# Activation tables of ScalarE loaded by explicit instructions in a transformer layer

**Trace summary.** How to read it: one execution, slowest core, us unless ns; L and a number is a source line. 1 busy time by engine, 2 the same in 40 slices (tenths; PEclk the granted TensorE clock), 3 DMA queues, 4 the chain that set the end, 5 groups by cost and what they waited for, 6 DMA issues and landing times.

```text
span 350.2 us, 6056 instructions
## 1 busy us (share of the span) xinstructions
PE 304.9 (87%) x2132; PEld 280.7 (80%) x2132; DVE 303.7 (87%) x560; ACT 188.1 (54%) x455; POOL 112.1 (32%) x83
## 2 busy tenths in 40 slices
PE   1686379696999799999999899999998999999886
PEld 0585269695999689898999689988997889989774
DVE  4889969999689996999789978998799978996952
ACT  3745319485353557546463556655472756744721
POOL 0666924338118040232146130414063212312000
PEclk9989859899899999999999999999999999999999
DMA  8924130121000000000000000000000000000000
GB/s 234 328 82 123 60 120 1 62 84 38 0 2 1 0 2 29 4 3 1 0 0 0 0 0 30 0 0 0 0 0 0 0 0 30 0 0 0 2 0 30
DMA packets 12478, 11.06 MB, mean 32 GB/s; under 512 B 432, under 2 KB 11184, under 8 KB 12464
## 3 DMA queue, kind: packets, MB, share of 16 engines
q1 hardware_dynamic: 12464, 10.88, 10.3%
HBM read 9.83 MB, written 1.05 MB: 31 GB/s over the span
## 4 chain that ended last, share of the span: by engine, by line
DVE 54%; PE 30%; issue 10%; ACT 2%; DMA 1%; SPq 1%; DVEq 0%
DVE p L567 13%; PE banks L737 8%; PE banks L739 7%; PE banks L738 7%; DVE rot L542 7%; DVE rot L541 6%; DVE qt L543 6%; PE banks L828 3%; DVE pt_lo L573 3%; DVE ot_lo L584 2%; DVE hid L614 2%; DVE mag L604 2%; DVE neg_max L558 2%; DMA stage<-in_L_ffn_w_gate_dram 1%; DVE hid L590 1%
## 5 line engine op out<-in xcount | busy, mean ns | idle before, releaser
L294 POOL TENSOR_TENSOR qt<-qt,rot 128x512 f32<-128x512 f32 x32 | 41.6, 1302 | 115.5 <-DVE qt L543 115.5
L567 DVE TENSOR_SCALAR p<-p,row_inv 128x128 f32<-128x128 f32 (+1 forms) x128 | 59.4, 534 | 0.6
L374 ACT CAST pt_hi<-banks 128x512 fp32r<-128x512 f32 x48 | 27.1, 591 | 48.1 <-PE banks L828 48.1
L737 PE MATMUL banks<-xt_hi,wq_hi 128*128 128x256 f32 x128 | 38.4, 300 | 7.6 <-DVE hid L590 5.4
L828 PE MATMUL banks<-ident,p 128*128 128x128 f32 x192 | 28.9, 284 | 15.9 <-DVE p L567 9.4
L573 DVE TENSOR_TENSOR pt_lo<-banks,pt_hi 128x512 fp32r<-128x512 f32 x48 | 31.7, 684 | 11.9 <-ACT pt_hi L374 11.8
L828 PEld LDWEIGHTS banks<-ident,p 128*128 128x128 f32 x192 | 22.4, 145 | 20.2 <-DVE p L567 10.0
L367 ACT ACTIVATE p<-banks,neg_max 128x256 f32<-128x256 f32 x64 | 29.5, 482 | 14.7 <-DVE neg_max L558 14.7
L738 PE MATMUL banks<-xt_lo,wq_hi 128*128 128x256 f32 x128 | 37.3, 291 | 0.0
L739 PE MATMUL banks<-xt_hi,wq_lo 128*128 128x256 f32 x128 | 37.3, 291 | 0.0
L737 PE MATMUL banks<-wo_hi,ot_hi 128*128 128x256 f32 x128 | 36.5, 285 | 0.0
(11 more groups left out here) (114 smaller groups left out, 929.1 us busy)
## 6 DMA issues: line engine op xcount, KB each, us to landing
wd<-in_L_attn_w_aq_dram SPq DMA_DIRECT2D x4, 512.0 KB, 6.1
stage<-in_L_attn_w_ao_dram SPq DMA_DIRECT2D x3, 512.0 KB, 3.5
x_sb<-in_L_attn_x_dram SPq DMA_DIRECT2D x4, 256.0 KB, 5.3
stage<-in_L_ffn_w_gate_dram SPq DMA_DIRECT2D x2, 512.0 KB, 4.5
wd<-in_L_ffn_w_down_dram SPq DMA_DIRECT2D x1, 1024.0 KB, 4.8
out_dram<-x_sb SPq DMA_DIRECT2D x4, 256.0 KB, 2.1
wd<-in_L_attn_w_ak_dram SPq DMA_DIRECT2D x1, 512.0 KB, 4.3
p<-in_L_ffn_w_up_dram SPq DMA_DIRECT2D x1, 512.0 KB, 6.1
```

The source lines that it names most:

```text
L294: pool.tensor_tensor(target, target, rot[:, i], ALU.add).then_inc(rope_done, 1)
L374: act.copy(pt_hi[:, j], tp[(5 * g + j) % 2].rearrange("p (h q) -> p h q", h=H)).then_inc(pt_hi_ready, 1)
L567: last = dve.tensor_scalar(p[:, h], p[:, h], row_inv[:, t, h:h + 1], None, ALU.mult)
L737: pe.matmul(out, left_hi, right_hi, start=start, stop=False, skip_group_check=shared)
```

**Starting point.**

| | before |
|---|---|
| time, median of 3 runs | 353.49 us |
| lowest and highest | 353.31 to 355.46 us |
| span of the profiled execution, first to last instruction | 350.2 us |
| TensorE busy | 304.9 us (87%) |
| VectorE busy | 303.7 us (87%) |
| ScalarE busy | 188.1 us (54%) |
| GpSimd busy | 112.1 us (32%) |
| chain that ended last: VectorE, TensorE, ScalarE | 54%, 30%, 2% |
| mean granted TensorE clock | 0.971 |

**Reference program.**

```python
xn = _layernorm(x, axis=-1)
x = x + attn(xn, w_aq, w_ak, w_av, w_ao) + ffn(xn, w_gate, w_up, w_down)

# attn
q = jnp.einsum('bim,ghmd->bghid', x, w_aq)
k = jnp.einsum('bim,gmd->bgid', x, w_ak)
v = jnp.einsum('bim,gmd->bgid', x, w_av)
q = _rope(q)
k = _rope(k)
s = jnp.einsum('bghid,bgjd->bghij', q * qk_mult, k * qk_mult)
s = s - INF_APPROX * mask
p = jax.nn.softmax(s, axis=-1)
o = jnp.einsum('bghij,bgjd->bghid', p, v)
r = jnp.einsum('bghid,ghdm->bim', o, w_ao)

# ffn
h = jax.nn.silu(jnp.einsum('bsh,hi->bsi', x, w_gate)) * jnp.einsum('bsh,hi->bsi', x, w_up)
h_sparse = _sparsify_2to4(h)
return jnp.einsum('bsi,ih->bsh', h_sparse, w_down)
```

**Modification.** Every table load is written by hand and stands right behind the last use of the table before it. Casts and copies, waits for data, and the magnitudes (Abs) now lie between the load and the first activation that needs it. In the first batch the load for the second square root stands ahead of the magnitudes.

```diff
+            def table_of(name):
+                act.preload_act_table_set(name)
+
             def first_batch():
                 xt_high(0)
                 for k in (GATE0_W, UP0_W, V_W, Q1_W, Q2_W, O0_W):
                     split_hi(k)
                 silu(0, 0, (0, 1))
+                table_of("exp_and_others")
                 exponentials(0)
                 split_hi(UP1_W)
                 values_high(0)
                 split_hi(Q3_W)
                 p_high(0, 0)
                 exponentials(1)
+                table_of("silu_and_others")
                 split_hi(GATE1_W)
                 rest_of_batch(0)
 
...
                 queries_high(it, 0)
                 p_high(before, 3)
                 exponentials(it * G)
+                table_of("silu_and_others")
                 heads_high(before, 3)
                 silu(it, 0, (0, 1))
+                table_of("exp_and_others")
                 queries_high(it, 1)
                 values_high(it)
                 p_high(it * G, 0, (0, 1))
                 exponentials(it * G + 1, (0,))
                 p_high(it * G, 0, (2,))
                 exponentials(it * G + 1, (1,))
+                table_of("silu_and_others")
                 rest_of_batch(it)
 
             def rest_of_batch(it):
                 first = isinstance(it, int)
                 heads_high(it * G, 0)
                 silu(it, 0, (2, 3))
+                table_of("sqrt_and_others" if first else "exp_and_others")
                 if first:
                     piece_split(act, UP1_W)
                 magnitudes(it, 0)
                 if first:
                     root(1)
+                    table_of("exp_and_others")
                     keys_high(0)
                 else:
                     queries_high(it, 2)
...
                 exponentials(it * G + 2, (1,))
+                table_of("silu_and_others")
                 p_high(it * G + 1, 1, (2,))
...
                 silu(it, 1, (2, 3))
+                table_of("exp_and_others")
                 if first:
                     piece_split(act, O2_W)
                 magnitudes(it, 1)
 
+            table_of("sqrt_and_others")
             root(0)
+            table_of("silu_and_others")
             split_hi(K_W)
             split_hi(Q0_W)
             first_batch()
```

**Estimate beforehand.** The prediction took the kernel as bound by turns of VectorE (54% of the chain) and TensorE (30%). Only the tail's -0.49 us counted: 353.49 - 0.49 = 353.0 us, range 351.7 to 354.6 us.

**Outcome.** Run time went up by 1.2%.

The changed kernel takes 356.8 us (median of 8 runs, 355.81 to 357.68) against 352.63 us for the kernel before in the same comparison (8 runs). The ratio is 1.0119, with a 95% interval from 1.0088 to 1.0149: the change makes the kernel slower by about 4.2 us. The forecast was 353.0 us, with a range up to 354.6 us, so this is a miss.

A forecast was written before the change was run, and what follows sets the result against it.

The forecast's parts named there:

- The step that failed: Inside a batch: earlier loads change nothing, since VectorE takes the consumers in program order, behind the eight divisions.
- The tail: After the last batch: magnitudes +0.79 us, load gone ahead of the last exponentials -1.28 us, together -0.49 us.
- The batch ends: Magnitudes and two casts of p come 0.79 us later; VectorE's 0.83 us of slack absorbs it, three times.
- The start: A load delays the first weight cast by about 0.9 us, but the chain starts at a later transfer: 0.
- The way to a slower kernel that was named: Neither 0.79 us at three batch boundaries nor the start's 0.9 us absorbed: 356.3 us; slower by over 1%: chance 0.05.

**Why the prediction was wrong.**

The prediction was 353.0 us, in a range up to 354.6 us: no gain or loss inside the batches, late casts absorbed at the batch ends, nothing at the start, and 0.49 us won in the tail. The kernel takes 356.8 us against 352.63 us.

- **The step that failed: that an earlier or later load inside a batch changes nothing, because VectorE takes its work in program order.** The prediction looked only at who consumes the exponentials and gating values. Two other things hang on ScalarE's order in the first batch: its casts that give the high parts of the output weights, and behind them GpSimd's subtractions that give the low parts, which slow VectorE down when they meet the wrong instruction. The early exponential table let one cast come 0.8 us sooner, and the subtraction behind it held one masked product for 2.57 us instead of 0.42 us; the group of four went from 1.43 to 3.58 us. The early gating table delayed the next cast, and the subtraction behind it fell whole on the first of eight divisions, which took 7.13 instead of 5.74 us together. This is the main cause: 3.5 of the 4.7 us between the two profiles. It is shown. With one more wait on GpSimd in the changed kernel, and no load moved, the first group went from 3.58 to 1.43 us. With that wait and the gating table's load put back behind the cast, both groups took their old 1.43 and 5.74 us, and the kernel took 352.58 us, a ratio of 0.9998. With such a wait added to the kernel before, so that a subtraction met the divisions, these took 7.18 us and the kernel 354.25 us, against 351.95 us without it. With just these two loads of 26 put back, the kernel took 352.08 us, against 351.64 us for the kernel before beside it.
- **The tail, forecast at -0.49 us, measured +0.55 us.** The forecast added 0.79 us for magnitudes that come late behind the early load, and took off 1.28 us for the load that no longer stands ahead of the last exponentials. The 0.79 us was right (0.82 us), and the last exponentials did start about 0.6 us earlier relative to the work before them. What was wrong is which of the two the end hangs on. In the kernel before VectorE was idle for just 0.17 us between the comparison of the magnitudes and the last divisions, so the saved load could give little more than that; it gave 0.27 us, and 0.82 - 0.27 = 0.55. The chain of waits named the load because it ended those 0.17 us. With the loads at the batch ends and in the tail back in their old place, the stretch from the third group's divisions to the last ones was again 18.03 us long instead of 18.57 us.
- **The batch ends, forecast at 0: right.** The loop's period is 76.73 us in both kernels. Of 0.83 us of slack ahead of VectorE's third subtraction of p 0.15 us was left.
- **The start, forecast at 0: not contradicted, and not shown either.** With that load alone put back the kernel took 356.57 us against 356.8 us, over four runs, which can't resolve the 0.58 us by which the two profiles differ ahead of the products. Where these come from stays open; the landing of a weight varied by 2 us between profiles, with and without the early load.
- **The way to a slower kernel that was named** (casts of p not absorbed at three batch ends, 2.4 us, and 0.9 us at the start: 356.3 us) comes close in size by luck. The delays at the batch ends were absorbed, and the loss arose inside the first batch.

VectorE's four masked products read two operands from SBUF, and the divisions read and write SBUF alone; the subtractions and maxima that read PSUM kept their 0.68 and 1.21 us beside the same GpSimd instruction in the kernel before. The Trainium skill, on the page "SBUF — State Buffer", section "Who interferes with whom", says that a VectorE instruction with two SBUF inputs contends with a GpSimd instruction that reads SBUF, that one in a mode that uses both ports contends with GpSimd too, and that whichever starts first holds the shared pair for its whole length. By that rule the fourth product, begun just behind GpSimd's 73.54 us, has to wait until about 76.03 us; it ended at about 76.3 us, and the trace agrees. The first division, begun 0.1 us behind the other subtraction, ended at about 86.05 us, just behind that subtraction's end at 85.97 us. No row names the mode in which the divisions ran.

**What to carry to other kernels.**

Before an instruction is moved on an engine off the critical path, list all that hangs on its neighbours in program order, and ask at what time the third engine will then run and which instructions of the critical one it will meet. A load hoisted into idle time saves nothing unless its old place ended a wait on the path, and how much it can save is the slack to the next bound, here 0.27 us, not its duration of 1.28 us. Where two engines disturb each other, a wait that keeps the helper off the sensitive instructions can help: one wait on GpSimd took the masked products back from 3.58 to 1.43 us, and with that wait and one load put back the kernel was as fast as the one before (ratio 0.9998).

**What the runs showed of the hardware.**

A 128x256 masked product with both operands in SBUF took 2.57 us instead of 0.42 us beside a 2.49 us GpSimd subtraction that had begun before it. Eight divisions took from 1.93 us (in the tail, GpSimd idle) to 9.64 us (in the first group, GpSimd busy nearly throughout) in the same shapes.

The table load cost 1.28 us and no more in either place. Before the last exponentials of the kernel before, the cast ended at 327.28 us, the load began at 327.30 and the first exponential at 328.59 us. In the tail of the changed kernel a gating activation ended at 326.37 us, the load began at 326.38 and the magnitudes at 327.68 us. Behind three loads in the loop of the kernel before stood a gap of about 0.13 us that no wait explains (one from 150.56 to 150.69 us). The Trainium skill, "ScalarE: Activation LUTs", section "What ACT_TABLE_LOAD costs", gives the same 1283 ns and adds a drain of about 1380 ns to each switch; no such drain shows here, where the neighbours follow within 0.02 us, and the measurement decides.
